# Last attention of a two-layer decoder, from a loop over chunks to one program of four stretches

**Profile.** One profiled execution on the slowest core, in us unless ns is written; L12 is line 12 of the kernel. 1 busy time (PEld: TensorE's weight loads), 2 busy tenths in 40 slices (PEclk: granted clock), 3 DMA queues, 4 the chain that ended last, 5 costly groups with the idle time before them and its releaser, 6 DMA issues. The chain is left out here.

```text
span 2349.2 us, 36183 instructions
## 1 busy us (share of the span) xinstructions
PE 1894.8 (81%) x14410; PEld 1244.4 (53%) x14410; DVE 1314.4 (56%) x1742; ACT 1025.2 (44%) x1787; POOL 732.2 (31%) x464
## 2 busy tenths in 40 slices
PE   2798698788689688889888986788888886887877
PEld 1476466467367266667666762444443441545445
DVE  4643643643554587998989952655555542434434
ACT  5455555455445455464555532344444433222122
POOL 0155055056056165676556750211100000000000
PEclk9999699699699698998999996989989777665676
DMA  5000000000000100000000000000000000000000
GB/s 204 5 1 6 5 1 6 5 1 1 9 2 1 54 1 1 1 1 1 1 1 1 1 28 1 2 2 2 2 1 2 1 2 0 1 5 4 0 4 4
DMA packets 4827, 21.65 MB, mean 9 GB/s; under 512 B 656, under 2 KB 1808, under 8 KB 3216
## 3 DMA queue, kind: packets, MB, share of 16 engines
q1 hardware_dynamic: 4688, 19.63, 2.3%
HBM read 18.58 MB, written 1.05 MB: 8 GB/s over the span
## 5 line engine op out<-in xcount | busy, mean ns | idle before, releaser
L1468 POOL TENSOR_TENSOR mb_hc<-mb_st,mb_cr 128x1024 f32<-128x1024 f32 x128 | 315.5, 2472 | 211.3 <-DVE mb_st L1558 209.3
L1558 DVE TENSOR_TENSOR_SCAN mb_st<-mb_da,psum 128x1024 f32<-128x1024 f32 x128 | 290.3, 2279 | 44.6 <-PE psum L1247 26.6
L1271 PEld LDWEIGHTS psum<-mb_hc,pack_const 128*128 128x128 f32 x2048 | 268.0, 205 | 7.8 <-issue 4.3
L1271 PE MATMUL psum<-mb_hc,pack_const 128*128 128x128 f32 x2048 | 268.6, 288 | 0.0
L1130 POOL TENSOR_TENSOR ffn_hl<-ffn_h,ffn_hh 128x512 fp32r<-128x512 f32 x128 | 164.8, 1289 | 139.7 <-ACT ffn_hh L1034 139.5
L1247 PE MATMUL psum<-mb_dg,mb_dut 64*128 64x256 f32 x1024 | 153.6, 420 | 54.6 <-DVE mb_st L1558 51.0
L913 POOL TENSOR_TENSOR moe_hl<-moe_h,moe_hh 128x512 fp32r<-128x512 f32 x64 | 82.6, 1316 | 338.3 <-ACT moe_hh L902 338.3
L1075 DVE SCALAR_TENSOR_TENSOR ffn_h<-psum,pack_ffn,ffn_s 128x512 f32<-128x512 f32 x128 | 95.7, 751 | 156.0 <-ACT ffn_s L1044 151.2
L1384 ACT ACTIVATE mb_da<-mb_dt,decay 128x512 f32<-128x512 f32 x256 | 169.3, 711 | 0.1
L1247 PEld LDWEIGHTS psum<-mb_dg,mb_dut 64*128 64x128 f32 x1024 | 95.5, 196 | 104.8 <-issue 81.5
L1330 ACT ACTIVATE mb_cr<-psum 128x512 f32<-128x512 f32 x128 | 75.8, 592 | 147.8 <-PE psum L1256 147.4
(11 more groups left out here) (370 smaller groups left out, 4046.6 us busy)
## 6 DMA issues: line engine op xcount, KB each, us to landing
landed<-pack_experts_dram SPq DMA_DIRECT2D x8, 1024.0 KB, 8.1
pack_cross<-pack_cross_dram SPq DMA_DIRECT2D x1, 3086.0 KB, 10.3
pack_setup<-pack_setup_dram SPq DMA_DIRECT2D x1, 1313.0 KB, 6.7
Xin<-xT_dram SPq DMA_DIRECT2D x5, 256.0 KB, 3.0
pack_last<-pack_last_dram SPq DMA_DIRECT2D x1, 1088.5 KB, 5.5
out_dram<-tokens SPq DMA_DIRECT2D x4, 256.0 KB, 2.2
pack_mamba<-pack_mamba_dram SPq DMA_DIRECT2D x1, 894.0 KB, 8.6
pack_const<-pack_const_dram SPq DMA_DIRECT2D x1, 631.5 KB, 3.9
```

Of the source, the lines that this page charges most:

```text
L1271: ins = matmul(k.ps[6 + t][:, p * PAIR:(p + 1) * PAIR], w["ident"], parts[:, :, t, n, :], start=False, stop=i >= 2 * SLOTS - GN and n == G ...
L1468: nc.gpsimd.tensor_tensor(four(hC[:, u % STR, :]), four(st[:, u % STR, :]), by, ALU.mult).then_inc(read, 1)
L1558: nc.vector.tensor_tensor_scan(st[:, u % STR, :][:, way], a[:, way], x[:, way], 0.0, ALU.mult, ALU.add).then_inc(ran, 1)
```

**Old kernel.**

| what | value |
|---|---|
| median of three runs | 2350.57 us |
| profiled execution, its own time | 2351.39 us |
| its span | 2349.2 us |
| mean granted TensorE clock | 0.843 |
| TensorE busy | 1894.8 us (81%) |
| VectorE busy | 1314.4 us (56%) |
| ScalarE busy | 1025.2 us (44%) |
| first projection of the last block starts | 1988.7 us |
| last store is issued | 2346.5 us |

**Computes.**

```python
def _L1_ffn_ref(x, g_info, W_qkv, W_proj, b_proj):
    B, N, C, H, REG = (1, 2309, 128, 16, 5)
    qkv = (x @ W_qkv).reshape(Bx, Nx, 3, H, D)
    q, k, v = (qkv[:, :, 0], qkv[:, :, 1], qkv[:, :, 2])
...
    sim = (qg_n[None, None] * q_n).sum(-1).mean(-1)
    sim = (sim - sim.min()) / (sim.max() - sim.min())
    pos = sim > 0.9
    logits = jnp.einsum('bqhd,bkhd->bhqk', q * scale, k)
    def masked_attn(tok_mask):
        key_mask = jnp.concatenate([jnp.ones((Bx, REG), bool), tok_mask], axis=1)
        l = jnp.where(key_mask[:, None, None, :], logits, -jnp.inf)
        return jnp.einsum('bhqk,bkhd->bqhd', jax.nn.softmax(l, axis=-1), v)
    x_pos = masked_attn(pos)
    x_neg = masked_attn(~pos)
    reg_out = (x_pos[:, :REG] + x_neg[:, :REG]) * 0.5
    tok_out = jnp.where(pos[:, :, None, None], x_pos[:, REG:], x_neg[:, REG:])
    out = jnp.concatenate([reg_out, tok_out], axis=1).reshape(Bx, Nx, Cx)
    return out @ W_proj + b_proj
...
x = _layernorm(x + _L1_ffn_ref(x, ...), axis=-1)
```

**Modification.** The loop, its stages and the classes for the projections go; the last block becomes one block of code, unrolled over five windows of 16 steps behind a first one without attention. In a window, units of chunk c run with projections of chunk c + 1 between them (one in each of the first 12 steps, through bank 7) and with the output projection and norm of chunk c - 1 (steps 3 to 9, through bank 5, 512 columns at a time). All scores use banks 0 and 1, so the scores of a unit wait until VectorE has read those of the unit before; `Q`, `K`, `V`, `O` and `Qx` have two buffers. Scores of the registers come after all other scores of the unit instead of between them, and behind a wait of their own. Transposes go to bank 2 alone. The masks are made for all 2048 tokens at the beginning, the copy of the tokens to `X` is gone, and the store of a chunk is issued as soon as its norm is done. The output of two attention banks is copied by one instruction instead of two.

```diff
-    with nc.Fori(0, NCH) as chunk:
-        with k.stage():
-            cols = bass.ds(chunk * CH, CH)
...
-                attention(k, "la_at", Q, K, V, float(8 ** -0.5), False, O, regs=Qx,
-                          before=LastProjections(k, "la_in", jobs, cols, qm, km, Q, Qx),
-                          after=ProductNorm(k, ctx, "lan", terms, X, k.tokens[:, cols], w["projb"]))
...
+        Q, K, V, O = (sb(n, [P, 2, 4, CH]) for n in ("q", "k", "v", "o"))
+        Qx, span = sb("qx", [P, 2, 4, BCH, 32]), sb("span", [2, 4])
...
+        bankA, bankB, extra_scores, extra_turned = k.ps[5], k.ps[7], k.ps[0][:, 256:256 + X], k.ps[6][:, 0:X]
+        units = k.ps_all[:, 0:2, 0:256].rearrange("p n (g k) -> p n g k", k=SEQ)
...
+        @block.tensor
+        def _(pe):
+            def score(u):
+                v, i = divmod(u, NU)
+                p, part = divmod(i, 2)
+                pe.wait_ge(gotB, 12 * v + 8)
+                if u:
+                    pe.wait_ge(lowered, u)
+                for b in range(2):
+                    tok = slice(p * PAIR + b * SEQ, p * PAIR + (b + 1) * SEQ)
+                    for t in range(4):
+                        for j in range(2 * part, 2 * part + 2):
+                            at = (t // 2) * P + b * SEQ
+                            ins = matmul(k.ps[j % 2][t % 2 * 64:t % 2 * 64 + 64, at:at + SEQ], Q[32 * j:32 * j + 32, v % 2, t, tok],
+                                         K[32 * j:32 * j + 32, v % 2, t, tok], start=True, stop=True)
+                if part == 0:
+                    pe.wait_ge(regd, v + 1)
+                    for b in range(2):
+                        tok = slice(p * PAIR + b * SEQ, p * PAIR + (b + 1) * SEQ)
+                        for t in range(4):
+                            ins = matmul(extra_scores[32 * t:32 * t + 32, b * SEQ:(b + 1) * SEQ], Qx[:, v % 2, t, 2 * p + b, :],
+                                         K[:, v % 2, t, tok], start=True, stop=True)
+                ins.then_inc(scored, 1)
+
+            def turn(u):
+                pe.wait_ge(weighed, u + 1)
+                if u:
+                    pe.wait_ge(turned_sb, u)
+                for c in range(4):
+                    ins = nc.tensor.transpose(k.ps[2][:, c * P:(c + 1) * P], prob[:, u % 2, c * P:(c + 1) * P], w["ident"])
+                if u % 2 == 0:
+                    ins = nc.tensor.transpose(extra_turned, prob[:, u % 2, W:], w["ident"])
+                ins.then_inc(turned, 1)
...
+            def mix_heads(v):
+                pe.wait_ge(mixed_sb, 4 * v + 4)
+                if v:
+                    pe.wait_ge(gotA, 3 * v)
+                for t in range(4):
+                    ins = matmul(bankA, w["proj"][:, t, :], O[:, v % 2, t, :], start=t == 0, stop=t == 3)
+                ins.then_inc(putA, 1)
...
+            def project(x, j):
+                if 12 * x + j:
+                    pe.wait_ge(gotB, 12 * x + j)
+                here, t = tokens[:, cols(x)], j % 4
+                if j < 8:
+                    matmul(bankB, wide[:, j // 4, t * P:(t + 1) * P], here, start=True, stop=False)
+                    ins = matmul(bankB, w["maskrowb"][:, :], (km if j // 4 else qm)[:, cols(x)], start=False, stop=True)
+                else:
+                    ins = matmul(bankB, here[:, t * PAIR:(t + 1) * PAIR], wide[:, 2, :], start=True, stop=True)
+                ins.then_inc(putB, 1)
+
+            pe.wait_ge(masked, 1)
+            for ss in range(-NS, NS * (NCH + 1)):
+                wi, s = divmod(ss, NS)
+                u, x, v = ss // 2, wi + 1, wi - 1
+                if s % 2 == 0:
+                    if 0 <= u < UNITS:
+                        turn(u)
+                    if 0 <= u + 1 < UNITS:
+                        score(u + 1)
+                elif 0 <= u - 1 < UNITS:
+                    weigh(u - 1)
+                if v >= 0:
+                    if s == 3:
+                        mix_heads(v)
+                    if s == 5:
+                        center(v)
+                    if s == 7:
+                        mean(v)
+                if x < NCH and s < 12:
+                    project(x, s)
...
+        @block.scalar
+        def _(act):
...
+            for ss in range(-NS, NS * (NCH + 1)):
+                wi, s = divmod(ss, NS)
+                u, x, v = ss // 2, wi + 1, wi - 1
+                if s % 2 == 0:
+                    if u % 2 == 1 and 0 <= u // 2 - 1 < UNITS // 2:
+                        copy_mixed(u // 2 - 1)
+                    if 0 <= u < UNITS:
+                        copy_turned(u)
+                elif 0 <= u + 1 < UNITS:
+                    exp(u + 1)
...
+                if x < NCH and s < 13 and s % 2 == 1:
+                    copy_projected(x, s - 1)
...
+        @block.vector
+        def _(dve):
...
+            ts(qm[:, :], k.sim[:, :], w["qa"], w["qc"], ALU.mult, ALU.add)
+            slink(ts(km[:, :], k.sim[:, :], w["ka"], w["kc"], ALU.mult, ALU.add))
+            nc.vector.memset(seqs(km[:, :])[:, :, 0:REG], 0.0).then_inc(masked, 1)
+            for ss in range(-NS, NS * (NCH + 1)):
+                wi, s = divmod(ss, NS)
+                u, x, v = ss // 2, wi + 1, wi - 1
+                if s % 2 == 0 and 0 <= u + 1 < UNITS:
+                    lower(u + 1)
+                if v >= 0:
+                    if s == 4:
+                        add_heads(v)
+                    if s == 9:
+                        normalise(v)
+                if x < NCH:
+                    if s < 13 and s >= 2 and s % 2 == 0:
+                        copy_projected(x, s - 1)
+                    if s == 5:
+                        registers(x)
+                if s % 2 == 1 and 0 <= u + 1 < UNITS:
+                    weigh(u + 1)
```

More of the change, by code:

```diff
@@ L1613, in _ @@
                     normalise(c - 1)
[L1616 to L1652, removed]
@@ L1655 @@
[L1655 to L1689, removed]
@@ L2191, in last @@
 def last(k):
-    nc, w = k.nc, k.w
-    Qx = k.keep("qx", [P, 4, BCH, 32])
-    seqs = lambda t: t[:, :].rearrange("p (b q) -> p b q", q=SEQ)
-    with k.stage():
[L2199 to L2216, removed]
@@ L2238, in last @@
-    with nc.Block() as block:
+    nc, w, tokens = k.nc, k.w, k.tokens
+    matmul, tt, stt, ts = nc.tensor.matmul, nc.vector.tensor_tensor, nc.vector.scalar_tensor_tensor, nc.vector.tensor_scalar
+    NU, NS, W, X = 8, 16, CH, PAIR
+    UNITS = NCH * NU
+    SCALE = float(8 ** -0.5)
+    cols = lambda c: slice(c * CH, (c + 1) * CH)
+    seqs = lambda t: t.rearrange("p (b q) -> p b q", q=SEQ)
+    wide = w["wide"]
+    with ExitStack() as ctx:
+        sb = lambda n, s, dt=F32: ctx.enter_context(nc.sbuf_tensor(f"la_{n}", s, dt))
+        Q, K, V, O = (sb(n, [P, 2, 4, CH]) for n in ("q", "k", "v", "o"))
+        Qx, span = sb("qx", [P, 2, 4, BCH, 32]), sb("span", [2, 4])
+        qm, km = sb("qm", [2, TOK], BF16), sb("km", [2, TOK], BF16)
+        prob, probT, extraT = sb("prob", [P, 2, W + X]), sb("probt", [P, 2, W]), sb("extrat", [P, 2, X])
+        top, whole = sb("top", [P, 2, 10]), sb("whole", [P, 2, 10])
+        Z, cen, sq, rstd = k.Z, sb("cen", [P, CH]), sb("sq", [P, CH]), sb("rstd", [P, CH])
+        schain, masked, cleared, putA, gotA, rooted, outd, putB, gotB, regd = (k.sem(f"la_{s}") for s in (
+            "schain", "masked", "cleared", "put_a", "got_a", "rooted", "outd", "put_b", "got_b", "regd"))
+        scored, lowered, expd, weighed, turned, turned_sb, added, mixed, mixed_sb, vchain = (k.sem(f"la_{s}") for s in (
+            "scored", "lowered", "expd", "weighed", "turned", "turned_sb", "added", "mixed", "mixed_sb", "vchain"))
+        A = {"heads": 0, "center": 1, "mean": 2}
+        bankA, bankB, extra_scores, extra_turned = k.ps[5], k.ps[7], k.ps[0][:, 256:256 + X], k.ps[6][:, 0:X]
+        units = k.ps_all[:, 0:2, 0:256].rearrange("p n (g k) -> p n g k", k=SEQ)
+        block = ctx.enter_context(nc.Block())
@@ L2239, in _, with weigh, center, mean @@
         @block.sync
         def _(sp):
+            for c in range(NCH):
+                sp.wait_ge(outd, c + 1)
+                sp.dma_start(k.aps["out"][:, cols(c)], tokens[:, cols(c)]).then_inc(k.stored, 16)
             sp.wait_ge(k.stored, 16 * NCH)
+        @block.tensor
[30 more added lines that the diff above has]
+                ins.then_inc(turned, 1)
+            def weigh(u):
+                v, i = divmod(u, NU)
+                p, part = divmod(i, 2)
+                pe.wait_ge(added, u + 1)
+                pe.wait_ge(gotB, 12 * v + 12)
+                if part == 0 and u:
+                    pe.wait_ge(mixed_sb, u // 2)
+                for b in range(2):
+                    rows = slice(b * SEQ, (b + 1) * SEQ)
+                    for t in range(4):
+                        for j in range(2 * part, 2 * part + 2):
+                            at = j % 2 * 256 + t * SEQ
+                            ins = matmul(k.ps[3 + b][32 * j:32 * j + 32, t * SEQ:(t + 1) * SEQ],
```

(142 more changed lines are left out.)

**Effect.** Faster: a run takes 1.3% less time than it did.

The changed kernel takes 2322.86 us (median of four runs, 2320.91 to 2323.27), against 2354.01 us for the kernel before in the same session: a ratio of 0.9869, 95% interval 0.9849 to 0.9889. It is 31 us faster, where 67 were forecast (2284 from 2350.57). The profiled execution took 2323.2 us over a span of 2321.4 us.

The account below looks back on a forecast made before the run. TensorE was taken to bound the last block: four stretches of 62 us, 30 and 14 make 292 us instead of 361, two us go to wider masks, giving 2284 us, range 2250 to 2315.

Parts of the forecast that it names:

- alternating register scores cost TensorE dearly: In the attention's scores: a unit with registers pays about 6.1 us in alternation, 2.5 to 3 us expected behind one another.
- 33.9 us of every chunk (projections and output) lose their own place: Projections (20.9 us) and output with norm (13.0 us) move into another chunk's attention, except at the two ends.
- TensorE's other work, about 5 us a unit, "mostly fits into VectorE's part": In each attention unit: TensorE's work outside the chain, about 5 us, mostly runs during VectorE's 3.5 us.
- a stretch takes 62 us: Each of the four attention stretches, one a chunk, was forecast at 62 us, with units of 7.8 us.
- The chain of a unit: One attention unit: scores about 2 us, VectorE 3.5, exponential 0.7, transposes 1.1, hand-overs 0.5, together 7.8 us.
- part of the clock should come back: TensorE's granted clock, 0.52 in the attention, should partly recover, since the cross attention on this schedule has 0.86.
- The ends: Outside the four stretches: 12 projections ahead of the first attention, 30 us, and one output behind the last, 14 us.
- The two us for wider masks: A cost of two us, counted beside the block's 292 us, for making wider masks.
- The strongest way to the other side: Clock near 0.5, TensorE's 76 us a chunk in series with 14 us hand-overs: kernel 2394 us; slower given 0.03.

**Why the prediction was wrong.**

The forecast was 2284 us, with a range of 2250 to 2315; the kernel took 2322.86 us. Why it is 31 us faster than before, and no more: moving the register scores out from between the plain ones made the kernel faster, and the rest of the change, as it was written, took about half of that back. With the register scores moved alone, in the loop as it was, the kernel took 2293.79 us, 57.6 us less than the 2351.36 us measured beside it; the whole change took 2322.86, which is 29 us more than that. With everything but that move it took 2401.08 us, 50 us more than before.

- **That alternating register scores cost TensorE dearly was right.** The forecast took 6.1 us in an even unit, and 2.5 to 3 us once they stand behind one another. They took 1.13 + 0.66 = 1.8 us at the lower clock. In the loop this alone shortened the first chunk's attention from 57.8 to 43.6 us.
- **That 33.9 us of every chunk (projections and output) lose their own place was right in the letter and wrong in the sum.** They did move between the attention units, but there they lengthened the units. The first three stretches, one for each chunk's attention, hold projections and took 76.2, 72.5 and 71.9 us; the fourth, without them, took 56.5.
- **The step that failed was that TensorE's other work, about 5 us a unit, "mostly fits into VectorE's part", so that a stretch takes 62 us.** The four stretches took 277 us and not 248, and this is 29 of the 41 us by which the block (333 us) missed its forecast (292). The sum held no term for what does not fit, though VectorE's part is 3.5 us in the forecast's own figures, and it left out the order in which VectorE serves TensorE. VectorE's copy of a projection out of the only projection bank stood behind the lowering, which reads scores that TensorE had still to make. So the bank came back late: TensorE waited 2.1 to 2.8 us for it five times in each stretch with projections, 12.4 us in the third. With that copy moved ahead of the lowering, and nothing else, the kernel took 2281.42 us, and the four stretches 63.7, 58.3, 56.7 and 57.5 us, 236 in all. So the size of the stretch without this wait was, if anything, forecast too long. That 2281.42 us lies beside the forecast of 2284 is in part luck: the stretches were then 12 us under their 248, and the ends 10.5 us over their 44 (35.5 and 19.0 us).
- **The chain of a unit was seen and sized about right** (scores, VectorE, exponential, transposes: 7.8 us forecast; 14.3 us measured for two units where nothing stands between). What was overlooked is that it leaves nothing to gain against the old order: in the loop with its register scores moved, where scores run two units ahead, two units take 10.0 us. With the scores put ahead of the transposes in the changed kernel, two units of the last stretch take 10.2 us and the kernel 2287.55 us.
- **That part of the clock should come back failed**: the block's granted clock stayed at 0.64, with 95 us of idle time on TensorE in the block where there had been 67. A part came back once the late copy was gone: the block rose to 0.66, its third stretch from 0.74 to 0.83, where the same products then kept TensorE busy for 45.5 us in place of 52.5; the first stretch stayed low (0.54 to 0.55).
- **The ends were too short in the sum**: the 12 projections ahead took 37.2 us and not 30, at a clock of 0.50 throughout; from the last transposes to the end it was 18.8 us and not 14. Together 12 us. The two us for wider masks did not appear: the first projection starts at 1988.4 us in place of 1988.7.
- **The strongest way to the other side** was that single banks put TensorE's 76 us a chunk in series with 14 us of hand-overs at a clock near 0.5, 90 us a stretch. It was right that a single bank makes TensorE wait. But TensorE had 52 to 55 us to do in a stretch with projections and not 76, two of the three ran at 0.73 and 0.74, and they took 72 to 76 us; and with the same single banks, the copy's new place took the wait away.

**What to carry to other kernels.**

When a change holds several steps, price each alone against the old program: here a reordering of 16 score groups, not mentioned in the change's name, gave 58 us, and the large restructuring lost 29 on top of it in the order in which it was written. With one copy moved, it came out 12 us ahead of the reordered loop (2281.42 for 2293.79 us): the order of the queues decided the sign. When work of one stage is put between units of another, read from the timeline at which point of its own queue the freeing engine gets to the shared bank: a copy of 0.7 us behind an operation that waits for the very engine that wants the bank costs the whole wait, here 36.9 us in 15 waits. And before giving up a lead (scores two units ahead), set the length of the resulting chain beside the old time for one unit.

**What the runs showed of the hardware.**

Changing between two kinds of small products on TensorE is dear. Eight groups of four plain score records (32 rows, 64 columns of weights) and two register ones (128 rows, 32 columns) took 8 x 0.76 = 6.1 us in alternation at 1.2 GHz, but 1.13 + 0.66 = 1.8 us sorted: with 15 changes in place of one, about 0.31 us for each of the 14 added. At 2.4 GHz it is 8 x 0.49 = 3.9 us against 0.69 + 0.43 = 1.1 us, 0.20 us for each. These are prices for an added change; what in it takes the time is not shown.

The Trainium skill, "TensorE: Matmul & The Clock Gate", Part 3, "The mechanism", says that a load of weights is pulled ahead of products in flight if its group of rows does not conflict with theirs, or if it goes to the background weight buffer. In the alternation each change goes between products on one group of rows and products on all four, so by the rule on rows the loads would have to wait there. But 16 register records in a row, all on the same four groups, took only 0.66 us, 0.04 us each, about as much as a plain one (1.13 us for 32). So the rule on rows alone does not explain the price, and no run here shows the mechanism.

A wait of 2.1 to 2.8 us, five times in 72 us, also cost busy time: in the third stretch, without it, the granted clock rose from 0.74 to 0.83 and the same 658 product records took 7.0 us less. Nearly half of what the earlier copy gave in that stretch is clock and not the wait itself. In the first stretch the clock did not follow (0.54 to 0.55, 55.3 to 53.3 us busy), so the gain in clock cannot be counted on.
